# Exponentials of both banks in one ScalarE instruction

### Which function is being tuned?

```python
x = x + tanh(g_xattn[0]) * _L0_xattn_ref(_layernorm(x), ctx_1024, w_q, w_kv, w_out, b_out)
x = x + tanh(g_ffn[0]) * _L0_ffn_ref(_layernorm(x), W1, W2, Wr)
# _L0_xattn_ref
attn = jnp.einsum('bnhd,bmhd->bhnm', q, k) * scale
attn = jax.nn.softmax(attn, axis=-1)
out = jnp.einsum('bhnm,bmhd->bnhd', attn, v).reshape(b, n, INNER)
```

### What does the change do?

The two PSUM banks become one tile, and `exps` handles both at once: two instructions of 1024 columns per unit in place of four of 512, one semaphore in place of two, and a wait for the subtractions of both halves. In ScalarE's list a unit's exponentials stand at the place of the first half in units 1, 2 and 3, and at the place of the second half, behind one eviction of q, in unit 0.

```diff
-        st_bank = [pb(f"st_bank{i}") for i in range(2)]
+        st_pair = ctx.enter_context(nc.psum_tensor("st_pair", [P, 2, 512], F32))
+        st_bank = [st_pair[:, i, :] for i in range(2)]
...
             def p_low(b, u, h):
...
-                pool.wait_ge(exp_done[h], g + 1)
+                pool.wait_ge(exp_done, g + 1)
...
-            def exps(b, u, h):
+            def exps(b, u):
...
                 if g:
-                    act.wait_ge(pT_low[h], g)
+                    for h in range(2):
+                        act.wait_ge(pT_low[h], g)
                 if g >= 2:
                     act.wait_ge(av_full, 2 * (g - 1))
-                nc.scalar.activation(pT32[:, h, :], st_bank[h][0:M, :], ACT.Exp, bias=exp_bias[0:M], scale=logit_scale[0:M])
-                nc.scalar.activation(pT[g % 2][:, 0, h, :], st_bank[h][0:M, :], ACT.Exp, bias=exp_bias[0:M],
-                                     scale=logit_scale[0:M]).then_inc(exp_done[h], 1)
+                nc.scalar.activation(pT32[:], st_pair[0:M], ACT.Exp, bias=exp_bias[0:M], scale=logit_scale[0:M])
+                nc.scalar.activation(pT[g % 2][:, 0], st_pair[0:M], ACT.Exp, bias=exp_bias[0:M],
+                                     scale=logit_scale[0:M]).then_inc(exp_done, 1)
...
-                exps(p, 0, 0)
                 q_high(p + 1, 1)
-                exps(p, 0, 1)
+                exps(p, 0)
...
-                exps(p, 1, 0)
+                exps(p, 1)
                 o_high(p - 1, 1, 1)
                 norm_x(p + 2)
-                exps(p, 1, 1)
...
-                exps(p, 2, 0)
-                exps(p, 2, 1)
+                exps(p, 2)
...
-                exps(p, 3, 0)
+                exps(p, 3)
...
-                exps(p, 3, 1)
```

More of the change, by code:

```diff
@@ L332, in build @@
         st_full = sem("st_full")
-        exp_done = [sem(f"exp_done{h}") for h in range(2)]
+        exp_done = sem("exp_done")
         pT_low = [sem(f"pT_low{h}") for h in range(2)]
@@ L1856, in col_scores @@
                 if g:
-                    for h in range(2):
-                        pe.wait_ge(exp_done[h], g)
+                    pe.wait_ge(exp_done, g)
                 else:
@@ L1922, in up_half @@
                 elif a == 0:
-                    for h in range(2):
-                        pe.wait_ge(exp_done[h], UNITS * B)
+                    pe.wait_ge(exp_done, UNITS * B)
                 for q in range(4):
```

### Where does the old version spend its time?

The page is one execution under the profiler, slowest core; times in us unless marked ns, Lnnn a source line. Parts: engine busy times, 40 slices in busy tenths (PEclk is TensorE's granted clock), DMA queues, the critical chain, the costliest instruction groups (busy, mean ns, idle before and its releaser), DMA issues.

```text
span 538.6 us, 17897 instructions
## 1 busy us (share of the span) xinstructions
PE 488.9 (91%) x6630; PEld 436.9 (81%) x6631; DVE 368.6 (68%) x858; ACT 371.2 (69%) x576; POOL 364.1 (68%) x373
## 2 busy tenths in 40 slices
PE   2879799999999999999577999889999999999994
PEld 2866688888897878888467899879898998989893
DVE  5799899899989989898996757533443443443431
ACT  1858999999899899989745676625545545546551
POOL 5387979798999999898987556534444453453433
PEclk9989889999999999999968999989999999999998
DMA  7952506153261617143255568866777777677632
GB/s 283 397 185 75 182 2 236 51 207 111 94 225 64 213 45 249 51 167 131 88 197 178 181 204 257 253 178 197 215 246 224 216 241 232 206 239 237 195 40 29
DMA packets 35040, 94.56 MB, mean 176 GB/s; under 512 B 4507, under 2 KB 24475, under 8 KB 27645
## 3 DMA queue, kind: packets, MB, share of 16 engines
q1 hardware_dynamic: 25812, 82.79, 44.2%
q0 software_dynamic: 8592, 10.81, 10.0%
q10 hardware_dynamic: 576, 0.14, 0.1%
HBM read 74.45 MB, written 19.28 MB: 174 GB/s over the span
## 4 chain that ended last, share of the span: by engine, by line
DMA 34%; POOL 30%; PE 12%; issue 12%; DVE 6%; ACT 5%; POOLq 0%; SPq 0%; ACTq 0%; DVEq 0%
DMA out<-yt,row_of 30%; POOL pT L605 8%; POOL stage L650 7%; POOL table L624 5%; PE j_bank L1656 4%; POOL w2s L654 2%; POOL stage L652 2%; POOL xg L691 2%; DMA stage<-in_w 2%; DMA found<-table,blk 1%; PE o_bank L1656 1%; DMA w2s<-in_wq 1%; ACT w2s L897 1%; POOL xres L614 1%; PE st_bank L1869 1%
## 5 line engine op out<-in xcount | busy, mean ns | idle before, releaser
L702 POOL DMA_INDIRECT out<-yt,row_of x39 | 63.1, 1618 | 108.9 <-DMA out<-yt,row_of 87.5
L1494 DVE SCALAR_TENSOR_TENSOR hT<-hf,h_scale,hT 128x512 f16<-128x512 f32 x78 | 58.5, 752 | 86.3 <-ACT hT L986 86.2
L1656 PE MATMUL st_bank<-xsT,w_tile 128*128 128x128 f16 x1872 | 114.4, 221 | 0.1
L1656 PEld LDWEIGHTS st_bank<-xsT,w_tile 128*128 128x128 f16 x1872 | 109.8, 99 | 1.9 <-issue 0.6
L1656 PE MATMUL o_bank<-w2s,hT 128*128 x936 | 108.9, 273 | 1.1 <-DVE yt L1503 1.1
L1656 PEld LDWEIGHTS o_bank<-w2s,hT 128*128 128x128 f16 x936 | 90.0, 98 | 11.6 <-issue 1.6
L980 ACT ACTIVATE hf<-st_bank,z_scale 128x512 f32<-128x512 f32 x78 | 52.9, 679 | 47.1 <-PE st_bank L1656 41.1
L605 POOL TENSOR_TENSOR pT<-pT 120x512 f16<-120x512 f32 x64 | 76.8, 1215 | 4.7 <-ACT pT L854 4.4
L986 ACT ACTIVATE hT<-hf,h_scale 128x512 f16<-128x512 f32 x78 | 56.3, 722 | 12.4 <-ACT hf L980 4.5
L650 POOL TENSOR_SCALAR stage<-stage,upw 128x512 f32<-128x512 f32 x32 | 57.5, 1796 | 4.4 <-ACT w_hi L953 4.3
L853 ACT ACTIVATE pT<-st_bank,exp_bias,logit_scale 120x512 f32<-120x512 f32 x64 | 50.0, 781 | 11.5 <-PE st_bank L1872 11.5
(11 more groups left out here) (218 smaller groups left out, 948.1 us busy)
## 6 DMA issues: line engine op xcount, KB each, us to landing
w_tile<-w_split SPq DMA_DIRECT2D x39, 1024.0 KB, 5.0
stage<-in_w SPq DMA_DIRECT2D x16, 1024.0 KB, 5.2
w_split<-w_hi SPq DMA_DIRECT2D x8, 512.0 KB, 2.8
w_split<-stage SPq DMA_DIRECT2D x8, 512.0 KB, 3.9
out<-x SPq DMA_DIRECT2D x17, 128.0 KB, 2.2
xin<-in_x SPq DMA_DIRECT2D x8, 256.0 KB
w2s<-in_wkv SPq DMA_DIRECT2D x2, 1024.0 KB, 12.1
xres<-in_x SPq DMA_DIRECT2D x16, 128.0 KB, 2.4
```

The lines of the kernel that those rows point to most:

```text
L702: pool.indirect_dma_start(out=out[0:rows], out_offset=bass.IndirectOffsetOnAxis(row_of[:, t:t + 1], 0), in_=yt[t % XG][:], in_offset=None, ...
L1494: nc.vector.scalar_tensor_tensor(out=hT[par][:, 1, 4 * a:4 * a + 4, :], in0=hf[par][:, 512 * a:512 * a + 512].rearrange("p (c n) -> p c n" ...
L1656: ins = pe.matmul(out, lhs[i](a), rhs[i](c), start=(i == 0 and a + c == 0), stop=(i == n - 1 and a == 1))
```

### How long did it take before?

| | |
|---|---|
| median of 3 runs | 543.71 us (540.07 to 543.77) |
| profiled execution, own time | 541.24 us |
| its span | 538.6 us |
| PE busy | 488.9 us (91%) |
| DVE busy | 368.6 us (68%) |
| ACT busy | 371.2 us (69%) |
| POOL busy | 364.1 us (68%) |
| chain that ended last, largest shares | DMA 34%, POOL 30%, PE 12% |

### Faster or slower?

New time over old: 1.030, so slower.

| | before | after |
|---|---|---|
| median | 541.34 us (539.0 to 546.32, 10 runs) | 559.51 us (554.97 to 563.49, 10 runs) |
| ratio | | 1.030, 95% interval 1.026 to 1.034 |
| profiled execution, span | 538.6 us | 556.8 us |
| ScalarE busy | 371.2 us | 357.0 us |
| last subtraction of the attention starts | 294.0 us | 310.7 us |

A forecast was written before the change was run, and what follows sets the result against it. No engine had room from about 48 to 290 us, with the chain of waits through GpSimd. GpSimd's added wait, 5 x 1.1 = 5.5 us, outweighed ScalarE's 12 us saving, hardly on the chain: 549.0 us, range 541 to 556.

The forecast's parts named there:

- The saving of ScalarE: All units' exponentials: a unit costs 2.3 us in place of 2.7, 12 us of ScalarE in all, hardly any on the chain.
- The loop of the third unit: Third unit of a batch: ScalarE begins only after both subtractions, at 151.75, so GpSimd stands still for 1.1 us per batch.
- In the other units it comes late enough.: Units other than the third: no added wait; the fourth's subtractions begin at 163.07, ScalarE was past the pair at 162.13.
- In about five of the eight batches; in the others TensorE bounds, and the wait hides.: Attention batches: the chain of waits stays on GpSimd in about five of eight, giving 5 x 1.1 = 5.5 us; elsewhere nothing.
- The side on which it could go wrong: Attention batches: TensorE sets their length and absorbs GpSimd's wait; a quarter of ScalarE's 12 us shortens other waits, giving 541 us.

### Why the forecast missed: the right mechanism in one unit, two loops not seen

**Main cause.** The kernel became 3.0% slower (medians 541.34 and 559.51 us), because the merged exponentials tied ScalarE and GpSimd into a chain of waits: a unit's exponentials wait for both subtractions of the unit before, and the first subtraction waits for both exponentials. GpSimd's idle time until the exponentials rose from 4.4 to 19.6 us, while the span grew by 18.2. With the fp16 result written first, so that only the second instruction waits for the subtractions, the ratio to the kernel before was 1.014 (interval 1.004 to 1.024) in place of 1.030 (1.026 to 1.034). With the first unit's exponentials also put back ahead of an eviction of q it was 1.009 (1.004 to 1.014). The wide instruction itself is not the cause, as both of these kernels have it.

**The saving of ScalarE.** It was taken as 12 us and worth almost nothing. Busy time fell by 14.2 us (371.2 to 357.0), and no run shows a gain from it, as the best kernel with merged exponentials was still at 1.006: right. An exponential of 1024 columns took 1.203 us against 0.781 for 512, so a column costs (1203 - 781) / 512 = 0.82 ns and an instruction 0.36 us besides, part of which overlaps its neighbour. The Trainium skill ("ScalarE: Activation LUTs", What ACT_TABLE_LOAD costs) gives 186 ns plus 0.833 ns per column plus about 93 ns for each operand that is a column of 128 values; an estimate from that page, with two such operands, is 799 and 1225 ns, and the trace agrees within 3%.

**The loop of the third unit.** The forecast was that GpSimd would stand still for 1.1 us per batch there. It stood for 1.18 us, in just five batches (5.9 us in all against the forecast 5.5): right, in mechanism, size and count.

**"In the other units it comes late enough."** This step, that the subtractions of the other units begin after ScalarE is done with their exponentials, failed. It was checked against the fourth unit alone. In the first unit the exponentials had been moved behind an eviction of q. That eviction waits for a q product, which stands in TensorE's list behind the value products, which wait for the fourth unit's subtractions: GpSimd waits there for something that it itself releases, for 0.63 to 2.30 us in each of six batches, 10.4 us in all, more than in the third unit. With this place alone put back, the wait was gone from 112 us on and a batch took 32.21 us; the ratio of 1.024 (1.015 to 1.034) is not clear of 1.030.

**The clock.** No term stood for it. TensorE's wait ahead of the value products grew from 0.7 to 2.1 us and more, and after most of these waits the granted clock fell (0.59 over 176 to 180 us), so that 12 products took 2.75 us in place of 1.48, inside the loop. A batch takes 34.51 us with such a fall and 32.91 without. Putting back the first unit's place alone, or writing the fp16 result first alone, was enough to keep the clock at 1.00 from 100 to 250 us; TensorE's wait there was then 0.85 to 1.35 us.

**"In about five of the eight batches; in the others TensorE bounds, and the wait hides."** The count held for the third unit's wait, the price did not. The sum had 5 x 1.1 = 5.5 us. All four batches between 115 and 252 us were 32.9 to 34.7 us long against 30.75: 2.2 us more at the full clock and 3.8 with the clock's fall, in place of 1.1.

**The side on which it could go wrong.** The way that was named, the wait hiding behind TensorE and 541 us, did not happen. What took the time past the top of the range, 556 us, was the missed loop of the first unit together with the clock: without that loop the ratio of 1.024 makes about 554 us, though its interval reaches past the top.

**What was hidden behind both.** In the second unit an eviction of the attention output used to stand between the halves. With both halves ahead of it, TensorE waits for a VectorE cast that waits for it, 0.91 us with instructions of 512 columns and 0.42 us with the merged ones. In the kernel before, this one move alone, with no instruction merged, gave a ratio of 1.009 (1.005 to 1.013) and a period of 31.81 us. In the changed kernel the longer loops cover it: with the first two places mended the period stood at 31.80, and with this eviction put ahead of the exponentials as well it fell to 31.44. That kernel, merged exponentials and all three places mended, was still at 1.006 (1.001 to 1.010). What is left fits the wait of 0.85 us per batch for a pair in place of a half, but that share was not isolated.

### What carries over to other kernels?

When two instructions on separate buffers become one, the consumer's start moves by the whole second half and the producer inherits the union of the waits. So walk every place that moved, in each unit of the pipeline, round its full ring of engines, and not only the unit that looks tightest. If one of two products of the same input can be written without a wait, write it first; in this kernel that reordering alone took back about half of the loss (1.030 to 1.014). The waits did not add up here: the longest loop set the period, and the next one showed only when it was cut (34.5, 31.86 and 31.44 us as loop after loop went). A saving on an engine with slack is best counted as zero until a wait for that engine is found on the chain.

### What did the runs show of the hardware?

In the execution of the kernel after, TensorE's granted clock fell after idle stretches of 2.40, 2.12 and 2.12 us (ended at 141.33, 175.91 and 243.32 us; 0.57, 0.59 and 0.59 over the 4 us after them) and not after another of 2.13 us (210.41 us). It fell after none of those of 1.5 us or less that six variants of the two kernels had in the same place between 100 and 250 us. Here a fall inside the loop cost about 1.6 us beyond the wait's own length (34.51 against 32.91 us).

In the kernel before with only the second unit's halves put together, a GpSimd subtraction took 1.603 us in place of 1.154 where VectorE was at work on the weights' low part, an instruction with two inputs in SBUF. Timelines of VectorE and GpSimd; the two subtractions last 2.72 us together:

```profile
186.37 0.79 DVE L1347 SCALAR_TENSOR_TENSOR w2s<-stage,upw,w2s 128x512 f16<-128x512 f32 x1
...
186.57 2.72 POOL L605 TENSOR_TENSOR pT<-pT 120x512 f16<-120x512 f32 x2
```

With no such instruction beside them, two took 2.27 us, as at 149.48 us in the kernel before. The Trainium skill ("SBUF — State Buffer", Who interferes with whom) says that such a VectorE instruction and a GpSimd instruction that reads SBUF exclude each other; the trace agrees with it, with 0.45 us. So a shift of a few tenths of a microsecond between the two engines can change the length of the work itself.
